# Causal attention in running steps: the mask inside VectorE's maximum and on GpSimd, the last layer norm in 16 pieces

## The chip, the cores and the metric

The kernel runs on one core of one Trainium2 chip. The metric is the device time of one execution in microseconds (us). TensorE (PE) multiplies matrices, VectorE (DVE), ScalarE (ACT) and GpSimd (POOL) work elementwise, SyncE (SP) issues most DMAs. Each engine runs its own instructions in order, and semaphores tie the engines together.

## The reference

Two layers on 8 sequences of 1024 positions with 256 channels, each an attention part and a feed-forward part, with a layer norm behind each of the four. The change touches the attention of the second layer and the last layer norm:

```python
kqv = x @ W_kqv
k, q, v = jnp.split(kqv, 3, axis=-1)               # 16 heads of 16 channels
rel = arange(S)[None, :] - arange(S)[:, None]
score = einsum('bqhd,bkhd->bhqk', q, k) / sqrt(256) + m[head] * rel
score = where(tril(ones((S, S))), score, -inf)
attn = softmax(score, axis=-1)
out = einsum('bhqk,bkhd->bqhd', attn, v)
x = layernorm(x + out)
...
x = layernorm(x + mixture_of_experts_layer(x))     # the end of the program
```

## The kernel before

The program runs stage after stage: a spectral matrix, linear attention with the spectral layer, **causal attention** (`causal_attention`), attention over the sequences at one position, routing, the experts, and **the last layer norm** (`final_norm`).

**Tiling of causal attention.** Eight sequences, each in two halves of 8 heads, each half in two groups of 4 heads. A half has 24 steps, written `STEPS`: (group g, query chunk c of 512, key tile j of 128), with j from 0 to 4c+3, so 12 steps per group. In a step PE makes the scores of one key tile against up to 512 queries for 4 heads (`scores`, L931, keys on the partitions, so transposed), ACT takes their exponential in two pairs of heads (L1011, into `pt`, three buffers), and PE multiplies by the values (`values`, L949, f32, into `av_bank`). Where the key tile crosses the diagonal (8 steps of 12; the widths are then 512, 384, 256 and 128 queries) a second matmul of 128 columns with an identity adds the mask to the bank (L934).

**Row maxima.** The exponent needs each query's maximum first. For a group this takes 48 units, (head, query tile, key chunk): PE computes up to 512 scores with queries on the partitions into a ring of three PSUM banks (L899); where the unit crosses the diagonal (32 units of 48) a matmul of 128 columns adds the mask (L902); DVE reduces the bank to its maximum (`cmax`, L1032) and frees it. The group's maxima (`guard`) are turned by PE (L909), copied by DVE (L1043), split in three bf16 parts by POOL (L1137 to L1143) and brought by two DMAs into three more rows of the queries' operand, so that the score matmul subtracts them.

**Order.** The order is written out by hand. `ring_uses` puts four units of the next half into each of the half's steps, two in each of the last four; a half takes `NS + 2` turns: behind its last step come two turns without scores, in which the last values, the last output and, in every second half, the statistics of the layer norm run (`statistics`, L1065). `values` of a step stand at the end of the next turn. A finished output is copied by ACT (`ot`, L1018), turned by PE through the ring (L915), divided by its sum by DVE (L1051, L1055), and added to the residual by POOL (`add_residual`, L1153), which also normalises (L1170). Ahead of the first step all 96 units of the first half run (`prologue`).

**The last layer norm.** `final_norm` takes one sequence of 1024 rows a turn, eight turns, with two buffers: SP loads 1 MB, DVE makes eight statistics and eight aggregates, POOL four small operations, ACT eight activations, and ACT issues the store. The load of turn n waits for the results of turn n-2.

`ticks` and `pool_ticks` are semaphores that SP and POOL raise between a wait and the instruction behind it, all over the program; nothing waits for them.

## Time and profile before

| | |
|---|---|
| time before, median of 3 runs | 3546.99 us (3542.47 to 3550.38) |
| the profiled execution | 3542.3 us, of which the profiled span is 3540.5 us |
| PE, DVE busy share of the span | 83%, 72% |
| ACT, POOL busy share of the span | 38%, 37% |
| granted clock of PE, mean | 0.893 |
| causal attention | about 700 to 1832 us |
| last layer norm | about 3456 to 3540 us |

Busy time of PE is modelled from pipelined matmuls, so the distance from one start to the next is the surer reading of what a matmul occupies. The span is in stages with different limits, and each stage has to be read by itself.

### The profile page before, as it was taken

What the parts mean: (1) busy time and instruction counts of PE and PEld (TensorE: products, weight loads), DVE (VectorE), ACT (ScalarE), POOL (GpSimd) and SP (SyncE); (2) the same over time, 40 slices, a digit from 0 to 9 for tenths busy, and PEclk for the clock granted to TensorE, in tenths of its full rate; (3) what the DMA queues carried; (4) which work ended last, traced back from release to release, by engine and by line L of the source; (5) the groups of instructions that cost most, each with busy time, mean ns of one, the idle gap of its engine ahead of it and who ended that gap; (6) DMA issues with size and microseconds to landing.
All of it is one profiled execution on the core that took longest, in us unless ns stands there. A gap on an engine that the chain in (4) does not pass through costs nothing. (4 is left out here: it accounts for less than half of the span.)

```text
span 3540.5 us, 49706 instructions
## 1 busy us (share of the span) xinstructions
PE 2932.8 (83%) x17796; PEld 1914.5 (54%) x17796; DVE 2553.1 (72%) x5175; ACT 1362.5 (38%) x2077; POOL 1295.0 (37%) x1288
## 2 busy tenths in 40 slices
PE   5887878689999999999956777534799999999990
PEld 3454444334444444444423545433699999999980
DVE  4788888498788788788717999958666666666643
ACT  2544444246556556555553444310112211221113
POOL 0233222300220220220226887803455555555532
PEclk8999999869999999999977776655899999999995
DMA  2223223354444444444211221220333343333226
GB/s 81 95 95 107 95 104 116 135 91 68 86 80 79 81 84 80 79 83 83 56 50 35 82 84 61 72 73 21 89 71 58 58 70 70 57 59 69 48 28 193
DMA packets 211086, 276.67 MB, mean 78 GB/s; under 512 B 38873, under 2 KB 170586, under 8 KB 207416
## 3 DMA queue, kind: packets, MB, share of 16 engines
q1 hardware_dynamic: 169624, 214.11, 24.3%
q0 software_dynamic: 32896, 51.01, 8.7%
q10 hardware_dynamic: 8320, 8.39, 0.7%
q8 instruction: 141, 2.31, 0.3%
q14 instruction: 105, 0.86, 0.1%
HBM read 164.04 MB, written 109.40 MB: 77 GB/s over the span
## 5 line engine op out<-in xcount | busy, mean ns | idle before, releaser
L1032 DVE TENSOR_REDUCE b_cmax<-b_ring 128x1 f32<-128x512 f32 (+3 forms) x1536 | 773.1, 552 | 178.6 <-PE b_ring L899 139.0
L1011 ACT ACTIVATE b_pt<-b_s 128x1024 f32<-128x1024 f32 (+3 forms) x768 | 607.6, 811 | 439.4 <-PE b_s L934 333.4
L899 PE MATMUL b_ring<-b_aug_k,b_aug_q 108*128 108x512 bf16 (+3 forms) x1536 | 513.5, 343 | 57.2 <-DVE b_aug_k L1118 25.8
L931 PE MATMUL b_s<-b_aug_q,b_aug_k 111*128 111x512 bf16 (+3 forms) x1536 | 496.0, 332 | 2.7 <-ACT b_pt L1011 2.5
L2254 ACT ACTIVATE e_hid<-e_h 128x512 f32<-128x512 f32 x320 | 192.0, 600 | 754.8 <-PE e_h L2212 719.8
L2171 POOL DMA_INDIRECT d_rows_all<-e_out,e_row x160 | 283.5, 1772 | 264.6 <-DVE e_out L2316 228.0
L2226 PE MATMUL e_o<-e_w_high,e_hid_high 128*128 128x256 f32 x1280 | 362.0, 283 | 0.0
L2226 PE MATMUL e_o<-e_w_low,e_hid_high 128*128 128x256 f32 x1280 | 361.6, 283 | 0.0
L2226 PE MATMUL e_o<-e_w_high,e_hid_low 128*128 128x256 f32 x1280 | 358.9, 280 | 0.0
L949 PE MATMUL b_av<-b_pt,b_v 128*32 128x512 f32 (+3 forms) x3072 | 329.6, 501 | 0.0
L1153 POOL TENSOR_TENSOR b_h<-b_xs,b_att 128x256 f32<-128x256 f32 x64 | 46.7, 729 | 763.3 <-DVEq L1058 710.0
L931 PEld LDWEIGHTS b_s<-b_aug_q,b_aug_k 111*128 111x128 bf16 x1536 | 150.3, 98 | 280.4 <-ACT b_pt L1011 222.8
L2316 DVE TENSOR_SCALAR e_out<-e_o,e_weight 128x256 f32<-128x256 f32 x160 | 70.1, 479 | 297.4 <-PE e_o L2226 297.4
L899 PEld LDWEIGHTS b_ring<-b_aug_k,b_aug_q 108*128 108x128 bf16 x1536 | 152.2, 100 | 197.9 <-DVE b_cmax L1032 99.1
L2212 PE MATMUL e_h<-e_xt_high,e_w_high 128*128 128x512 f32 x640 | 257.1, 402 | 0.0
L2212 PE MATMUL e_h<-e_xt_low,e_w_high 128*128 128x512 f32 x640 | 253.8, 397 | 0.0
L2212 PE MATMUL e_h<-e_xt_high,e_w_low 128*128 128x512 f32 x640 | 253.6, 396 | 0.0
L2226 PEld LDWEIGHTS e_o<-e_w_high,e_hid_low 128*128 128x128 f32 x1280 | 243.4, 190 | 0.0
L2226 PEld LDWEIGHTS e_o<-e_w_low,e_hid_high 128*128 128x128 f32 x1280 | 240.3, 188 | 1.7
L2226 PEld LDWEIGHTS e_o<-e_w_high,e_hid_high 128*128 128x128 f32 x1280 | 239.4, 187 | 1.8
L2284 DVE TENSOR_TENSOR e_hid_low<-e_hid,e_hid_high 128x512 fp32r<-128x512 f32 x320 | 222.0, 694 | 24.2 <-issue 0.4
L902 PE MATMUL b_ring<-b_mask,b_eye_b 128*128 128x128 bf16 x1024 | 231.8, 227 | 0.0
(239 smaller groups left out, 5715.6 us busy)
## 6 DMA issues: line engine op xcount, KB each, us to landing
d_split<-a_parts SPq DMA_DIRECT2D x64, 384.0 KB, 2.6
b_aug_q<-d_split SPq DMA_DIRECT2D x192, 128.0 KB, 4.7
b_aug_k<-d_split SPq DMA_DIRECT2D x192, 128.0 KB, 7.3
d_v<-a_vs SPq DMA_DIRECT2D x8, 2048.0 KB, 6.4
b_v<-d_v SPq DMA_DIRECT2D x16, 1024.0 KB, 5.0
e_w_full<-in_w SPq DMA_DIRECT2D x16, 1024.0 KB, 5.8
a_xt<-in_xT SPq DMA_DIRECT2D x8, 1024.0 KB, 7.3
a_xs<-in_x SPq DMA_DIRECT2D x8, 1024.0 KB, 5.4
```

The costliest lines, as they stand in the source:

```text
L899: mm = pe.matmul(bank[:, 0:n_keys], q[0:SCORE_ROWS, hd, t * P:t * P + P], k[0:SCORE_ROWS, hd, 512 * kc:512 * kc + n_keys], start=True, sto ...
L902: mm = pe.matmul(bank[:, n_keys - P:n_keys], eye_b[:, :], mask[:, 0, :], start=False, stop=True)
L931: mm = pe.matmul(bank[:, hh, 0:n], aug["k"][half][0:ROWS, hd, j * P:j * P + P], aug["q"][half][0:ROWS, hd, lo:lo + n], start=True, stop=no ...
L949: mm = pe.matmul(av_bank[hh * VW:hh * VW + VW, lo - 512 * c:512], v[half][:, j, g * G + hh, :], pt[:, k % 3, hh, 0:n], start=(j == 0), sto ...
L1011: act.activation(pt[:, k % 3, 2 * pair:2 * pair + 2, 0:n], s_bank[pair][:, :, 0:n], ACT.Exp).then_inc(exp_done.sem, 1)
L1032: dve.tensor_reduce(cmax[:, g, hd % G, t, kc:kc + 1], ring_bank[at % 3][:, 0:n_keys], AX.X, ALU.max).then_inc(ring_read.sem, 1)
L2171: pool.indirect_dma_start(rows_all, bass.IndirectOffsetOnAxis(ap=row[:, u % RING, a:a + 1], axis=0), out[:, u % 2, a, :], None, bounds_che ...
L2212: mm = pe.matmul(h_bank[n % H_BANKS][:, :], w[:, k, f * P:f * P + P], x[:, u % 2, k, :], start=(m == 0), stop=(m == len(terms) - 1))
L2226: mm = pe.matmul(o_bank[pair][:, (a % 2) * D:(a % 2) * D + D], h[:, u % 2, f, a * P:a * P + P], w[:, f, :], start=(m == 0), stop=(m == len ...
L2254: act.activation(hid[:, n % HID, :], h_bank[n % H_BANKS][:, :], ACT.Gelu).then_inc(gelu_done.sem, 1)
L2284: return dve.tensor_tensor(low, full, high, ALU.subtract)
L2316: ins = dve.tensor_scalar(out[:, u % 2, a, :], o_bank[pair][:, (a % 2) * D:(a % 2) * D + D], weight[:, u % RING, a:a + 1], None, ALU.mult)
```

## The change

Outside `causal_attention` and `final_norm` only the `ticks` go.

In `causal_attention`:

- The 24 steps of a half become one run of 384 steps over all halves (`K_STEPS`), with no turns between halves. Each step has four units of row maxima, always those of the step that lies 19 ahead (`LEAD` 7 and one group of 12). Ahead of the first step run 76 units and one guard.
- The mask matmuls of the row maxima (L902) go. For the 32 diagonal units of a group DVE calls `tensor_tensor_reduce`, which adds a mask tile from SBUF to the bank, writes the sum into the bank and gives the maximum. It is built as two instructions. The 16 other units keep `tensor_reduce`.
- The mask matmuls of the scores (L934) go. Sixteen more rows of the operands, a mask by blocks of 8 keys and queries, make the scores of whole blocks above the diagonal very low; so the 128 queries on the diagonal have a matmul of their own over all 128 rows, and the rest of the width a second one. What is left of the triangle within blocks is set to zero by POOL on the exponentials (`mask_diagonal`, an `affine_select` of 4 x 128 columns), once in each of the 8 diagonal steps of 12. The values of a diagonal step wait for it (`masked`).
- `values` of step k stand at the end of step k+2, where they stood at the end of the turn behind their own; ACT's copy of an output, its turning and its division move back by one step with them.
- Statistics stand two steps behind the output that they need, and the four normalising operations of POOL are spread over four steps. The residual is loaded by SP in two parts.

In `final_norm` there are 16 pieces of 512 rows. All pieces have their own space, the result is written in place, six loads are issued ahead, and SP issues the stores and, behind each, the load of the piece six on. In DRAM each partition's four rows lie together (`(p t) d`), where before they lay 128 rows apart.

```diff
-    MAX_COUNTS = [4] * (NS - 2) + [2] * 4
+    LEAD = 7
+    LAST = K_STEPS + 10
+    def ring_uses(k):
+        gaps = [[] for _ in range(4)]
+        n = k + LEAD + GROUP_STEPS
+        if n // GROUP_STEPS < GROUPS:
+            for gap in range(4):
+                gaps[gap].append(("max", n // GROUP_STEPS, n % GROUP_STEPS * 4 + gap))
...
-                if diagonal:
-                    mm = pe.matmul(bank[:, n_keys - P:n_keys], eye_b[:, :], mask[:, 0, :], start=False, stop=True)
...
-                if diagonal:
-                    mm = pe.matmul(bank[:, hh, 0:P], eye_b[:, :], mask[:, 1, :], start=False, stop=True)
+                if is_diagonal(k):
+                    past = P
+                    mm = pe.matmul(s_bank[pair][:, hh, 0:P], keys, queries[:, 0:P], start=True, stop=True)
+                if past < n:
+                    mm = pe.matmul(s_bank[pair][:, hh, past:n], keys[0:ROWS], queries[0:ROWS, past:n], start=True,
+                                   stop=True)
...
-                    if 1 <= k <= NS:
-                        values(i, half, k - 1)
+                if 2 <= k < K_STEPS + 2:
+                    values(k - 2)
...
+                if n_keys == P * (t + 1) - 512 * kc:
+                    scores = ring_bank[at % 3][:, 0:n_keys]
+                    dve.tensor_tensor_reduce(scores, scores, mask[:, 512 - n_keys:512], 1.0, -3e38, ALU.add, ALU.max,
+                                             cmax[:, g, hd, t, kc:kc + 1]).then_inc(ring_read.sem, 1)
...
+            def mask_diagonal(k):
+                tile = pt[:, k % 3, :, 0:P]
+                pool.wait_ge(exp_done.sem, exp_done.at(k, 1))
+                pool.affine_select(tile, tile, pattern=[[0, G], [1, P]], base=0, channel_multiplier=-1,
+                                   compare_op=ALU.is_ge, fill=0.0).then_inc(masked.sem, 1)
...
@@ final_norm
-                sp.wait_ge(res_done.sem, res_done.at(i, k - 2))
-                sp.dma_start(r[:, k], sequence(rows_all, i, k)).then_inc(r_in[k].sem, 16)
+            for n in range(AHEAD):
+                sp.dma_start(r[:, n], piece(rows_all, n)).then_inc(r_in[n].sem, 16)
+            for n in range(PIECES):
+                sp.wait_ge(res_done.sem, res_done.at(n))
+                sp.dma_start(piece(out, n), r[:, n]).then_inc(res_out.sem, 16)
+                if n + AHEAD < PIECES:
+                    sp.dma_start(r[:, n + AHEAD], piece(rows_all, n + AHEAD)).then_inc(r_in[n % AHEAD].sem, 16)
```

PE, the ninth step of a half (key tile 4 of the second chunk, 512 queries, on the diagonal), before. b_s are the scores, b_ring the row maxima's bank, b_av the values' product:

```order
L931 MATMUL b_s0<-b_aug_q0,b_aug_k0 128x512 [waits b_exp_done]
L899 MATMUL b_ring0<-b_aug_k1,b_aug_q1 128x128 [waits b_ring_read]
L902 MATMUL b_ring0<-b_mask,b_eye_b 128x128
L931 MATMUL b_s0<-b_aug_q0,b_aug_k0 128x512
L899 MATMUL b_ring1<-b_aug_k1,b_aug_q1 128x256 [waits b_ring_read]
L902 MATMUL b_ring1<-b_mask,b_eye_b 128x128
L931 MATMUL b_s1<-b_aug_q0,b_aug_k0 128x512 [waits b_exp_done]
L899 MATMUL b_ring2<-b_aug_k1,b_aug_q1 128x384 [waits b_ring_read]
L902 MATMUL b_ring2<-b_mask,b_eye_b 128x128
```

PE with the change, a step with all of its diagonal parts:

```order
L917 MATMUL b_s<-b_aug_q,b_aug_k 128x128 [waits b_exp_done]
L919 MATMUL b_s<-b_aug_q,b_aug_k 128x384
L879 MATMUL b_ring<-b_aug_k,b_aug_q 128x128 [waits b_ring_read]
L917 MATMUL b_s<-b_aug_q,b_aug_k 128x128
L919 MATMUL b_s<-b_aug_q,b_aug_k 128x384
L879 MATMUL b_ring<-b_aug_k,b_aug_q 128x256 [waits b_ring_read]
L917 MATMUL b_s<-b_aug_q,b_aug_k 128x128 [waits b_exp_done]
L919 MATMUL b_s<-b_aug_q,b_aug_k 128x384
L879 MATMUL b_ring<-b_aug_k,b_aug_q 128x384 [waits b_ring_read]
```

The two mask matmuls of a head and unit are gone, and the width of 512 is split into 128 and 384.

DVE, a stretch of row maxima with the change (before, each of these was one TENSOR_REDUCE of L1032):

```order
L996 TENSOR_REDUCE b_cmax<-b_ring 128x1 [waits b_ring_ready]
L993 ISA b_ring,b_cmax<-b_ring,b_mask 128x128 [waits b_ring_ready]
L993 ISA b_cmax 128x1
L996 TENSOR_REDUCE b_cmax<-b_ring 128x1 [waits b_ring_ready]
L993 ISA b_ring,b_cmax<-b_ring,b_mask 128x256 [waits b_ring_ready]
L993 ISA b_cmax 128x1
```

Each diagonal unit is now a pass over scores and mask and a second instruction that hands out the maximum.

POOL around the normalising of a sequence, before (b_h is the residual sum, b_x3s the normalised row):

```order
L1163 TENSOR_SCALAR b_var<-b_mv 128x4 [waits b_x3_out,b_mv_done]
L1165 TENSOR_TENSOR b_rstd<-b_var,b_neg_half 128x4 [waits b_eps_added]
L1170 TENSOR_SCALAR b_x3s<-b_h,b_mv,b_rstd 128x256 [waits b_rstd_done]
L1170 TENSOR_SCALAR b_x3s<-b_h,b_mv,b_rstd 128x256 x3
L1153 TENSOR_TENSOR b_h<-b_xs,b_att 128x4x64 [waits b_att_done]
```

and with the change:

```order
L1100 AFFINE_SELECT b_pt<-b_pt 128x4x128 [waits b_exp_done] x2
L1117 TENSOR_SCALAR b_var<-b_mv 128x4 [waits b_mv_done]
L1119 TENSOR_TENSOR b_rstd<-b_var,b_neg_half 128x4 [waits b_rstd_step]
L1126 TENSOR_SCALAR b_x3s<-b_h,b_mv,b_rstd 128x256 [waits b_x3_out0,b_rstd_step]
L1100 AFFINE_SELECT b_pt<-b_pt 128x4x128 [waits b_exp_done]
L1126 TENSOR_SCALAR b_x3s<-b_h,b_mv,b_rstd 128x256
L1100 AFFINE_SELECT b_pt<-b_pt 128x4x128 [waits b_exp_done]
```

POOL's new masking stands between the older operations, and the values' matmuls wait for it.

## Rows read from the trace of the kernel before

**Rows 1.** Stretches: window us, length, busy us of PE, PEld, DVE, ACT, POOL, clock, DMA

```profile
722.00:770.10 48.10, 44.22 (x162) 15.52 (x163) 46.45 (x99) 7.04 (x7) 1.39 (x4) 0.50 0.66 103
...
1773.30:1821.00 47.70, 44.03 (x365) 16.02 (x363) 4.79 (x18) 38.33 (x52) 10.42 (x14) 1.00 0.01 2
3458.00:3541.00 83.00, 0.00 (x0) 0.00 (x0) 26.82 (x128) 32.30 (x64) 19.00 (x33) 0.50 0.62 202
```

**Rows 2.** Timeline of ACT, output copies only: start us, length us, what, idle before

```profile
1165.70 0.60 ACT L1018 ACTIVATE b_ot<-b_av 128x512 f32<-128x512 f32 x1 [1.11 <-PE b_av L949]
1184.55 0.60 ACT L1018 ACTIVATE b_ot<-b_av 128x512 f32<-128x512 f32 x1
...
1216.53 0.60 ACT L1018 ACTIVATE b_ot<-b_av 128x512 f32<-128x512 f32 x1
1235.32 0.60 ACT L1018 ACTIVATE b_ot<-b_av 128x512 f32<-128x512 f32 x1 [1.11 <-PE b_av L949]
...
1300.47 0.60 ACT L1018 ACTIVATE b_ot<-b_av 128x512 f32<-128x512 f32 x1 [1.11 <-PE b_av L949]
```

**Rows 3.** Waits, 800 to 1500 us: who waited for whom, us, times, longest

```profile
PEld b_ring L899 <- DVE b_cmax L1032: 46.5, 126, 2.7
```

**Rows 4.** Timeline of PE, pieces of three steps: start us, length us

```profile
1203.52 0.39 PE L931 MATMUL b_s<-b_aug_q,b_aug_k 111*128 111x512 bf16 x1
1203.74 0.22 PE L934 MATMUL b_s<-b_mask,b_eye_b 128*128 128x128 bf16 x1
1203.81 0.22 PE L899 MATMUL b_ring<-b_aug_k,b_aug_q 108*128 108x128 bf16 x1
...
1206.91 0.66 PE L915 MATMUL b_ring<-b_eye,b_ot 128*128 128x128 f32 x4
...
1208.11 1.07 PE L949 MATMUL b_av<-b_pt,b_v 128*32 128x512 f32 x8
1209.11 0.28 PE L931 MATMUL b_s<-b_aug_q,b_aug_k 111*128 111x256 bf16 x1
```

**Rows 5.** Instruction groups by shape, 760 to 1832 us: busy, mean ns, idle before

```profile
L1032 DVE TENSOR_REDUCE b_cmax<-b_ring 128x1 f32<-128x512 f32 x732 | 492.0, 686 | 150.3 <-PE b_ring L899 139.0 <-PE b_ring L902 1.0 <-issue 0.5
...
L1032 DVE TENSOR_REDUCE b_cmax<-b_ring 128x1 f32<-128x384 f32 x243 | 134.1, 552 | 2.9 <-PE b_ring L902 0.7
...
L1032 DVE TENSOR_REDUCE b_cmax<-b_ring 128x1 f32<-128x256 f32 x243 | 101.7, 419 | 6.5 <-PE b_ring L902 0.3
...
L1032 DVE TENSOR_REDUCE b_cmax<-b_ring 128x1 f32<-128x128 f32 x243 | 69.2, 285 | 17.9 <-PE b_ring L902 16.9
...
L1065 DVE BATCH_NORM_STATS2 b_st<-b_h 128x6 f32<-128x256 f32 x64 | 22.4, 412 | 8.9 <-POOL b_h L1153 8.9
```

**Rows 6.** Timeline of DVE round a finished output and a guard

```profile
968.58 0.25 DVE L1051 RECIPROCAL b_rc<-b_ring 128x16 f32<-128x16 f32 x1
...
969.47 1.68 DVE L1032 TENSOR_REDUCE b_cmax<-b_ring 128x1 f32<-128x128 f32 x4
971.07 0.27 DVE L1043 COPY b_g_full<-b_ring 32x128 f32<-32x128 f32 x1
971.48 0.69 DVE L1032 TENSOR_REDUCE b_cmax<-b_ring 128x1 f32<-128x512 f32 x1
```

**Rows 7.** Timeline of DVE, operations with an accumulator in two other stages

```profile
583.00 0.75 DVE L509 SCALAR_TENSOR_TENSOR a_junk<-a_v,a_bv,a_keys 128x512 f32<-128x512 f32 x1
583.67 0.08 DVE L509 DVE_READ_ACCUMULATOR a_junk<-a_v,a_bv,a_keys 128x1 f32 x1
...
2440.02 0.34 DVE L2006 SCALAR_TENSOR_TENSOR s_junk<-s_bank,s_place,s_token 128x128 f32<-128x128 f32 x1
...
2440.28 0.35 DVE L2006 SCALAR_TENSOR_TENSOR s_junk<-s_bank,s_place,s_token 128x128 f32<-128x128 f32 x1
```

**Rows 8.** Instruction groups by shape on POOL, whole span

```profile
L1170 POOL TENSOR_SCALAR b_x3s<-b_h,b_mv,b_rstd 128x256 f32<-128x256 f32 x64 | 77.5, 1223 | 3.4 <-POOL b_rstd L1165 3.4
...
L1153 POOL TENSOR_TENSOR b_h<-b_xs,b_att 128x256 f32<-128x256 f32 x64 | 46.7, 729 | 763.3 <-DVEq L1058 710.0 <-issue 53.3
...
L1335 POOL TENSOR_TENSOR c_prod<-c_qkv 128x512 f32<-128x512 f32 x16 | 23.0, 1460 | 2.3 <-DVE c_sc L1587 2.3
```

**Rows 9.** DMA, 3456 to 3541 us in 40 slices: moved GB/s

```profile
GB/s 0 34 358 360 235 0 0 0 0 111 354 386 364 386 360 13 0 13 224 386 376 293 386 299 0 0 64 295 386 333 344 386 173 0 0 321 172 28 347 118
```

More of the change, by code:

```diff
@@ L709, in causal_attention @@
-    MAX_COUNTS = [4] * (NS - 2) + [2] * 4
-    RING_USES = [ring_uses(more) for more in (False, True)]
-    PROLOGUE_ORDER = [("max", n) for n in range(2 * NM)]
-    PROLOGUE_ORDER.insert(NM + 1, ("guard", 1, 0))
-    ORDER = [[use for gaps in steps for gap in gaps for use in gap] for steps in RING_USES]
-    PROLOGUE_USES, USES = len(PROLOGUE_ORDER), len(ORDER[1])
-    assert USES % 3 == 0
+    HALVES = 2 * N
+    K_STEPS = HALVES * NS
+    GROUP_STEPS = NS // 2
+    GROUPS = 2 * HALVES
+    UNITS = [(hd, t, kc) for hd in range(G) for t in range(NT) for kc in range(1 + (t >= 4))]
@@ L882, in _ @@
+            for c in range(2):
+                sp.wait_ge(x3_out[c].sem, x3_out[c].at(N - 1))
         @block.tensor
@@ new lines, in turn_guard, with turn_output @@
+            def turn_guard(group):
+                pe.wait_ge(guard_done.sem, guard_done.at(group))
+                bank = bank_of(("guard", group))
+                pe.transpose(bank[0:G * NT, 0:P], guard[:, group % 2, :], eye[:, :]).then_inc(ring_ready.sem, 1)
+            def turn_output(n):
+                pe.wait_ge(ot_copied.sem, ot_copied.at(n))
+                bank = bank_of(("out", n))
+                for t in range(4):
+                    mm = pe.transpose(bank[:, t * P:t * P + P], ot[:, t * P:t * P + P], eye[:, :])
+                mm.then_inc(ring_ready.sem, 1)
@@ L923, in scores @@
                 hd = g * G + head
-                diagonal = j >= 4 * c
-                if k % 12 == 0 and head == 0:
-                    pe.wait_ge(guard_in[g].sem, guard_in[g].at(i, half))
-                bank = s_bank[pair]
-                if hh == 0:
-                    pe.wait_ge(exp_done.sem, exp_done.at(i, (half * NS + k - 1) * 2 + pair))
-                mm = pe.matmul(bank[:, hh, 0:n], aug["k"][half][0:ROWS, hd, j * P:j * P + P],
-                               aug["q"][half][0:ROWS, hd, lo:lo + n], start=True, stop=not diagonal)
@@ L987, in _ @@
-            turns(pe, half_turn, prologue)
+            for use in AHEAD:
+                ring_use(use)
+            for k in range(K_STEPS + 3):
+                for gap, uses in enumerate(ring_uses(k)):
+                    if k < K_STEPS:
+                        scores(k, gap)
+                    for use in uses:
+                        ring_use(use)
+                if 2 <= k < K_STEPS + 2:
+                    values(k - 2)
         @block.scalar
         def _(act):
-            act.sem_inc(exp_done.sem, exp_done.start)
@@ L1020, in _ @@
-            turns(act, half_turn)
+            for k in range(K_STEPS + 2):
+                if k < K_STEPS:
+                    g, c, j = step_of(k)
+                    lo, n = width(c, j)
+                    for pair in range(2):
+                        act.wait_ge(s_ready.sem, s_ready.at(k, pair))
+                        if pair == 0 and k >= 3:
+                            act.wait_ge(av_done.sem, av_done.at(k - 3))
+                        act.activation(pt[:, k % 3, 2 * pair:2 * pair + 2, 0:n], s_bank[pair][:, :, 0:n],
+                                       ACT.Exp).then_inc(exp_done.sem, 1)
+                out = output_of(k - 2)
+                if out is not None:
+                    act.wait_ge(av_done.sem, av_done.at(k - 2))
+                    if out >= 1:
+                        act.wait_ge(att_done.sem, att_done.at(out - 1))
+                    act.activation(ot[:, :], av_bank[:, :], ACT.Copy).then_inc(ot_copied.sem, 1)
@@ L2336, in _, with final_norm @@
             copy_out(TURNS - 1, UNITS - 1)
-def final_norm(nc, rows_all, out, ticks, pool_ticks):
+def final_norm(nc, rows_all, out):
+    HALF = NT // 2
+    PIECES = 2 * N
+    AHEAD = 6
     with ExitStack() as ctx:
@@ L2437, in _ @@
[L2437 to L2439 removed]
+            for n in range(PIECES):
+                act.wait_ge(shift_done.sem, shift_done.at(n))
+                for t in range(HALF):
+                    ins = act.activation(r[:, n, t, :], r[:, n, t, :], ACT.Identity, bias=shift[:, n, t:t + 1],
+                                         scale=rstd[:, n, t:t + 1])
+                ins.then_inc(res_done.sem, 1)
```

639 lines of the change are left out of this document (272 added, 367 removed).

## The prediction

> **What bounds the kernel now.** The busy shares of the whole span say little, so I read the stretches first. The change touches two stages. The last layer norm [rows 1] takes 83 us with DVE busy 27, ACT 32 and POOL 19 us: no engine bounds it. Its DMA runs at up to 386 GB/s for a while and then at 0 [rows 9]: with two buffers the loads wait for results, and the results for loads. In causal attention I take the copies of finished outputs as a clock, four in each half. The same copy in two successive halves is 65.15 us apart (1235.32 to 1300.47) or 69.62 us (1165.70 to 1235.32), in turns, while 12 steps in the middle of a half take 31.98 us (1184.55 to 1216.53) [rows 2]. So a half is two times 31.98 plus 1.2 us of turning over, and every second one has 4.5 us more.
>
> Inside the 12 steps I add up starts on PE [rows 4]. A matmul of 512 columns occupies 0.22 us (1203.52 to 1203.74), in proportion for fewer; a mask matmul 0.055 to 0.07; the values of a step at width 512 1.00 us (1208.11 to 1209.11) with about 0.10 ahead of them, at 384, 256 and 128 columns about 0.2 less each time; turning an output about 0.5 (0.66 long with its pipelined end). Scores and row maxima have 18,432 columns each in 12 steps, 7.7 us each; the values 10.6; outputs and guard 1.1; 64 masks 3.5. That is 30.6 of 31.98 us: **PE bounds the steps**, with 1.4 us of waits.
>
> DVE: its maxima last 686, 552, 419 and 285 ns [rows 5], and a run of them overlaps by about 80 ns, so one occupies 0.61, 0.47, 0.34 or 0.20 us. In 12 steps there are 24 of 512 and 8 of each of the others: 22.6 us by unrounded starts. An output costs 0.89 (968.58 to 969.47, two of them), a guard about 0.5 (0.41 from 971.07 to 971.48 and a short maximum) [rows 6], statistics 3.4 us per 48 steps (eight of 412 ns overlapping, and aggregates) [rows 5], 0.85 here. Sum 25.7 us: 80% of the pitch, close behind PE.
>
> **The change part by part.**
> *Masks off PE.* 32 masks on the scores and 32 on the maxima leave per 12 steps, 3.5 us. The split of a diagonal width adds instructions and no columns; in the rows a narrow matmul follows the one ahead at its own width [rows 4], so I give it 0. PE is left with 27.1 us.
>
> *The mask on DVE.* 32 units in 12 steps become an operation with an accumulator. Not in the trace as such. Nearest: a three-operand operation with an accumulator, scores in PSUM, at 512 columns occupies 0.67 us up to its short second part (583.00 to 583.67), against 0.61 for the reduce, and at 128 columns 0.27 with everything (2440.02 to 2440.28), against 0.20 [rows 7, 5]. So +0.07 each, 2.2 us per 12 steps. Bounds: 0, if the plain pass is as short as a reduce and the second part is hidden, and +0.23 if nothing overlaps (0.75 and 0.08 against 0.61). I take +0.07, which both rows give. DVE then has 27.9 us against PE's 27.1: **the bound passes to DVE, and both are nearly full.**
>
> *How two nearly full engines add.* The ring has three banks, less than a step of slack, so I compare them step by step. The maxima repeat by three steps with DVE cost 1.89, 1.89 and 2.43. For the 12 steps of a group, PE: 2.11, 1.90, 2.56, 1.69, 2.32, 1.95, 3.04, 2.75, 2.49, 2.33, 2.33, 1.64; DVE: 1.89, 2.43, 2.78, 1.89, 2.43, 2.39, 2.78, 2.43, 1.89, 1.89, 2.43, 1.89. The larger of each pair sums to 29.0; with the statistics 29.8. I take 30.0 us, 2.50 a step. Below, it cannot be under DVE's 27.9 (2.33 a step). Above, today's 1.4 us of waits on top gives 31.4 (2.62).
>
> *Running steps.* The 1.2 us a half and the extra 4.5 us go. The latter stands where DVE's statistics wait for POOL's sum (8.9 us of idle in all [rows 5]) and PE then for a bank, up to 2.7 us [rows 3]; with the change the statistics stand two steps behind, so that wait is over when they come. What is late next is their own 3.4 us per 48 steps on a full DVE, counted above.
>
> *Ahead and behind.* Today 96 units run ahead in 48.1 us with DVE busy 46.45 [rows 1]; now 76, so 10 us less, and 51 of them cost 0.07 more: -6.4 us. The last 19 steps have no maxima. The last 24 of before take 47.7 us, 1.99 a step [rows 1]; without masks I take 1.85, 35 us.
>
> *Mask on POOL.* Not in the trace: 512 columns of f32. Nearest: a two-input product of 512 at 1.46 us; a two-operation pass of 256 at 1.22, so up to 2.4 for 512 [rows 8]. Below, the sum of 256 columns at 0.73 is the least [rows 8]. I take 1.5. Eight of them with POOL's older work (two sums of 0.73, a guard's split of some 2 us, a quarter of eight normalisings at 1.22 and their roots, about 3) make 12 + 6.5 = 18.5 us in 12 steps: hidden. The values now stand two steps back, so a mask has from the end of its exponential to there about 3.5 us; behind it on PE wait the next scores. Only round the four normalisings does POOL fall behind by 2 or 3 us, once in 24 steps. By the Trainium skill, GPSIMD Engine Reference, section 3.1, a loop over one input can go at 1.8 cycles an element and two inputs cost 2.6; by the first, 512 elements would be 0.77 us, an estimate from that page, and the sum would stay as it is.
>
> *Guard chain.* From its turning to the step that needs it are now 7 steps, 17 us, where there were 11; POOL's split and the two DMAs behind it on SP need some 11. Hidden, with 6 us to spare. SP's twelve operand loads stand five steps ahead of it. The ticks cost nothing that a wait shows: 0, at most 2 us of gain.
>
> *The last layer norm.* 16.8 MB at 386 GB/s are 43.5 us, at the 358 to 360 of the first loads 46.9 [rows 9]. The engines have less: a piece is 2.0 us on ACT (half of 32.3/8), under 2 on DVE, about 2 on POOL, 34 us in all. Two us to the first byte, 2 of idle before the first store, 3 for the last store: 54 of 83 us, **-29** (between -20 and -36).
>
> **The sum.** Causal loop before: 770.1 to 1821, 1050.9 us [rows 1]. After: 365 steps x 2.50 + 35 = 947.7, so -103; ahead -6.4, the longer tail +1.5: **-108**. With -29: -137. Against the profiled execution 3542.3 - 137 = 3405; the median of the runs is 4.7 above that execution, so 3410.
>
> **The rivals.**
> *Better overlap.* DVE alone sets the pace at 2.33 to 2.42 a step: 30 to 62 us less, 3348 to 3380. For it: the ring did keep PE at 96%. Against: half of the steps have 1.1 us of values with no maximum in them, in which three full banks (1.5 us) just run out.
> *A dearer maximum.* At up to +0.23 the DVE sum is 33.0, with a microsecond of waits 34: 2.84 a step, 3534. For it: the sum goes back to PSUM, which no row shows. So 3450 to 3535.
> *Slower: the maximum at half rate.* If the new pass takes two cycles a column, the mean diagonal unit (320 columns) costs 0.33 more again; DVE has 38.6 us, 3.22 a step, +263 us: 3670. The point from which it decides is 34.8 us in 12 steps (2.90 a step), that is +0.29 a unit. By the Trainium skill, Vector Engine (DVE) Microarchitecture Reference, section 7, an operation of this family with two f32 sources in SBUF halves its rate; here one source is in PSUM, and the rows of the other operation show 1.3 ns a column [rows 7], so I give it little.
> *Slower: the mask on POOL.* Above 2.9 us each POOL is over 30 us in 12 steps and sets the pace; above 3.5 the kernel is slower. The rows reach 2.4.
> *The clock.* Ahead of the first step it stands at 0.50 with PE waiting for DVE; in the last half, PE busy 44 of 47.7 us, at 1.00 [rows 1]. With the change PE has 27.1 of 30 us, about as much. A us at half clock costs up to half a us; some tens of them: +10 to 30.
> *The last stage keeps its pace* (loads and stores on one queue, which I have not seen together): 3439.
>
> **How the numbers follow.** Forecast 3410, 3380 to 3450: 0.52. Better overlap: 0.16. Dearer maximum or clock: 0.22, a little of it within 0.2% of before. Half rate 0.06, POOL 0.04. The range that leaves out 2 in 10 is 3350 to 3510. Within 0.2%, what a measurement of this kernel can tell from no change, 0.02; slower 0.10; faster 0.88.
>
> **What would show it.** Output copies 12 steps apart at 30 us, the same in every half, with no 4.5 us more. The new pass about 0.35, 0.48, 0.62 and 0.75 us long for its four widths, its second part 0.08. DVE over 90% busy in the loop, and PE's waits on DVE's maxima grown. The mask on POOL 1.5 us. The last stage 54 us at 350 GB/s or more. The forecast is wrong if the pass overlaps less, if the values wait for POOL, or if the clock dips.

## The result and the profile after

| | before | after |
|---|---|---|
| median of four runs, us | 3548.3 (3542.5 to 3550.4) | 3430.1 (3427.0 to 3431.3) |
| ratio | | 0.9668, 95% interval 0.9651 to 0.9685 |
| span of the profiled execution, us | 3540.5 | 3428.0 |
| causal attention, first to last instruction, us | 1132.9 | 1051.8 |
| of it ahead of the first exponential | 71.7 | 57.1 |
| first to last exponential | 1048.7 | 979.2 |
| behind it | 12.5 | 15.6 |
| last layer norm, first instruction to the end, us | 82.4 | 47.3 |

118 us less by the medians and 112.5 by the profiled spans, against 137 forecast. The causal stage begins 3.1 us later (701.7 against 698.6), and the stages between it and the last one keep their lengths within 2 us, so the difference lies in the two stages, but not in the proportions of the forecast: the causal stage gave 81 us (108 forecast), the last one 35 (29). Within the causal stage the loop, first to last exponential, gave 69.5 us where I had 103, and what stands ahead of it 14.6 where I had 6.4.

Lines of the page of the changed kernel, from its first two parts:

```profile
span 3428.0 us, 47863 instructions
...
PE 2836.6 (83%) x16516; PEld 1831.4 (53%) x16516; DVE 2581.5 (75%) x6198; ACT 1353.8 (39%) x2077; POOL 1440.5 (42%) x1568
...
PEclk8999999869999999999977777655899999999996
```

1280 matmuls are gone, and with the second half of each maximum VectorE has 1023 records more for only 28 us more of work.

The copies of finished outputs, as in [rows 2], in the timeline of ACT:

```profile
1165.00 0.59 ACT L978 ACTIVATE b_ot<-b_av 128x512 f32<-128x512 f32 x1
...
1195.33 0.59 ACT L978 ACTIVATE b_ot<-b_av 128x512 f32<-128x512 f32 x1
...
1225.66 0.59 ACT L978 ACTIVATE b_ot<-b_av 128x512 f32<-128x512 f32 x1
...
1256.92 0.59 ACT L978 ACTIVATE b_ot<-b_av 128x512 f32<-128x512 f32 x1
...
1290.27 0.59 ACT L978 ACTIVATE b_ot<-b_av 128x512 f32<-128x512 f32 x1
```

Twelve steps take 30.33 us, with no extra microsecond where a half begins. I call such a group of 12 steps, with no statistics in it, a quiet group. But two groups in four are longer: here 31.26 and 33.35. Step by step, the group of 31.26 has 0.94 us more at one step, where the first half's statistics stand, and the next one 1.57 us more where the second half's stand. What is left, 1.45 us, is TensorE's clock. Stretches of the trace (window, length, busy us of PE, PEld, DVE, ACT, POOL, clock, DMA): a quiet group, the 365 steps with maxima, two stretches round a statistics burst, the last stage:

```profile
1068.00:1098.30 30.30, 29.16 (x228) 11.90 (x226) 26.66 (x87) 19.57 (x26) 7.90 (x14) 1.00 0.48 90
758.80:1702.30 943.50, 891.76 (x6823) 363.62 (x6820) 832.90 (x2724) 594.93 (x791) 323.75 (x508) 0.99 0.44 83
...
1016.30:1021.20 4.90, 3.12 (x19) 1.21 (x20) 4.35 (x20) 2.54 (x3) 1.81 (x6) 0.86 0.55 202
...
1019.80:1023.20 3.40, 3.40 (x15) 1.81 (x12) 2.26 (x9) 2.02 (x3) 3.00 (x5) 0.50 0.07 19
...
3380.70:3428.00 47.30, 0.00 (x0) 0.00 (x0) 28.09 (x128) 32.74 (x64) 27.36 (x65) 0.50 0.92 355
```

The step from 1016.3 is 4.90 us instead of 2.78. The timeline of DVE there:

```profile
1016.54 1.40 DVE L1036 BATCH_NORM_STATS2 b_st<-b_h 128x6 f32<-128x256 f32 x4
1018.01 0.38 DVE L1039 BATCH_NORM_AGGREGATE b_mv<-b_st 128x2 f32<-128x6 f32 x4
1018.31 0.27 DVE L993 CUSTOM_DVE_ANT_0 b_ring<-b_ring,b_mask 128x128 f32<-128x128 f32 x1
```

And the longest wait of PE between 1016 and 1021 us (us, times, longest):

```profile
PE b_ring L879 <- DVE b_cmax L993: 1.4, 1, 1.4
```

VectorE does 1.8 us of statistics in a row while all three banks are full; TensorE stops for 1.4 us and then runs 3.4 us at 0.50, its lower level of 1.2 GHz. The same pause of 1.4 us (1.65 in the seventh) stands in each of the seven sequences whose steps go on; the dip follows three of them. In the kernel before, the pause at this place was 2.35 us, and a dip of 3.4 or 6.8 us followed it in all seven.

The maxima [rows 5], groups of instructions by shape, 759 to 1743 us:

```profile
L996 DVE TENSOR_REDUCE b_cmax<-b_ring 128x1 f32<-128x512 f32 x488 | 335.8, 688 | 73.0 <-PE b_ring L879 66.1
L993 DVE CUSTOM_DVE_ANT_0 b_ring<-b_ring,b_mask 128x512 f32<-128x512 f32 x243 | 172.6, 710 | 0.0
L993 DVE CUSTOM_DVE_ANT_0 b_ring<-b_ring,b_mask 128x384 f32<-128x384 f32 x243 | 138.3, 569 | 5.3 <-issue 5.3
L993 DVE DVE_READ_ACCUMULATOR2_ANT b_cmax<- 128x1 f32 x972 | 137.6, 142 | 0.0
L993 DVE CUSTOM_DVE_ANT_0 b_ring<-b_ring,b_mask 128x256 f32<-128x256 f32 x243 | 105.9, 436 | 5.3 <-PE b_ring L879 4.2 <-issue 1.1
L993 DVE CUSTOM_DVE_ANT_0 b_ring<-b_ring,b_mask 128x128 f32<-128x128 f32 x243 | 72.2, 297 | 6.2 <-PE b_ring L879 6.2
```

The new pass is 12 to 24 ns longer than the reduction of its width. Its second part takes 142 ns, but the timeline below shows the next pass starting together with it. The mask on GpSimd, beside [rows 8], in the groups by shape of the whole span:

```profile
L1100 POOL TENSOR_SCALAR_AFFINE_SELECT b_pt<-b_pt 128x512 f32<-128x512 f32 x256 | 162.5, 635 | 456.7 <-ACT b_pt L971 456.7
```

The DMA of the last stage, 3379 to 3428 us in 40 slices, beside [rows 9]:

```profile
GB/s 0 0 130 328 405 354 425 421 418 94 374 191 385 311 368 405 398 421 421 421 421 415 415 415 425 421 421 421 415 415 421 425 418 428 415 288 341 94 321 107
```

Why a quiet group takes 30.33 us when PE's own sum is 27.1 shows in a step of only 256 query columns, which takes 3.10 us (1071.98 to 1075.08). First PE, then DVE, from their timelines:

```profile
1071.90 0.22 PE L919 MATMUL b_s<-b_aug_q,b_aug_k 111*128 111x128 bf16 x1
1072.48 0.63 PE L892 MATMUL b_ring<-b_eye,b_ot 128*128 128x128 f32 x4 [0.35 <-DVE b_cmax L993]
```

```profile
1070.51 0.56 DVE L993 CUSTOM_DVE_ANT_0 b_ring<-b_ring,b_mask 128x384 f32<-128x384 f32 x1
1070.98 0.14 DVE L993 DVE_READ_ACCUMULATOR2_ANT b_cmax<- 128x1 f32 x1
1070.98 0.69 DVE L996 TENSOR_REDUCE b_cmax<-b_ring 128x1 f32<-128x512 f32 x1
1071.59 0.69 DVE L993 CUSTOM_DVE_ANT_0 b_ring<-b_ring,b_mask 128x512 f32<-128x512 f32 x1
```

Here TensorE has little to do of its own, but VectorE is behind with maxima of 384, 512 and 512 keys handed over in the step ahead. TensorE finds no free bank for the output's turning and stands, and VectorE's next work is late with it. In other steps it is VectorE that waits (66 us in the row of the plain reductions).

### The profile page after: what moved, and what is told of

The parts are those of the page before. It is cut to its first block and busy times, and to the rows that moved or that the text cites. A ratio compares the mean times of both kernels' runs of the same rounds, so it can differ in the third digit from the quotient of the medians.

```text
span 3428.0 us, 47863 instructions
## 1 busy us (share of the span) xinstructions
PE 2836.6 (83%) x16516; PEld 1831.4 (53%) x16516; DVE 2581.5 (75%) x6198; ACT 1353.8 (39%) x2077; POOL 1440.5 (42%) x1568
## 5 line engine op out<-in xcount | busy, mean ns | idle before, releaser
L879 PE MATMUL b_ring<-b_aug_k,b_aug_q 108*128 108x512 bf16 (+3 forms) x1536 | 502.5, 339 | 60.0 <-DMA b_aug_k<-d_split 23.7
L993 DVE CUSTOM_DVE_ANT_0 b_ring<-b_ring,b_mask 128x128 f32<-128x128 f32 (+3 forms) x1024 | 489.7, 503 | 17.0 <-PE b_ring L879 10.6
L996 DVE TENSOR_REDUCE b_cmax<-b_ring 128x1 f32<-128x512 f32 x512 | 352.3, 688 | 73.0 <-PE b_ring L879 66.1
L919 PE MATMUL b_s<-b_aug_q,b_aug_k 111*128 111x512 bf16 (+3 forms) x1280 | 393.2, 320 | 1.0 <-ACT b_pt L971 0.8
L2106 POOL DMA_INDIRECT d_rows_all<-e_out,e_row x160 | 264.9, 1655 | 286.0 <-DVE e_out L2251 249.4
L1100 POOL TENSOR_SCALAR_AFFINE_SELECT b_pt<-b_pt 128x512 f32<-128x512 f32 x256 | 162.5, 635 | 456.7 <-ACT b_pt L971 456.7
L917 PE MATMUL b_s<-b_aug_q,b_aug_k 128*128 128x128 bf16 x1024 | 216.5, 223 | 0.9 <-ACT b_pt L971 0.6
```

The source lines that it names most:

```text
L879: pe.matmul(bank[:, 0:n_keys], q[0:SCORE_ROWS, hd, t * P:t * P + P], k[0:SCORE_ROWS, hd, 512 * kc:512 * kc + n_keys], start=True, stop=Tru ...
L917: mm = pe.matmul(s_bank[pair][:, hh, 0:P], keys, queries[:, 0:P], start=True, stop=True)
L919: mm = pe.matmul(s_bank[pair][:, hh, past:n], keys[0:ROWS], queries[0:ROWS, past:n], start=True, stop=True)
L993: dve.tensor_tensor_reduce(scores, scores, mask[:, 512 - n_keys:512], 1.0, -3e38, ALU.add, ALU.max, cmax[:, g, hd, t, kc:kc + 1]).then_inc ...
L996: dve.tensor_reduce(cmax[:, g, hd, t, kc:kc + 1], ring_bank[at % 3][:, 0:n_keys], AX.X, ALU.max).then_inc(ring_read.sem, 1)
L2106: pool.indirect_dma_start(rows_all, bass.IndirectOffsetOnAxis(ap=row[:, u % RING, a:a + 1], axis=0), out[:, u % 2, a, :], None, bounds_che ...
```

## The experiments

In these comparisons the kernel before ran at 3545 to 3547 us, and at 3548 beside the changed kernel, so the medians can be set side by side with 3430.1 of the changed kernel, to some 3 us.

### The two parts apart

The last stage of the kernel before in the changed kernel:

```diff
-            return dram[n * HALF * P:(n + 1) * HALF * P, :].rearrange("(p t) d -> p t d", p=P)
+            return dram[bass.ds((i * 2 + k) * S, S), :].rearrange("(t p) d -> p t d", p=P)
...
-            for n in range(AHEAD):
-                sp.dma_start(r[:, n], piece(rows_all, n)).then_inc(r_in[n].sem, 16)
...
+                sp.wait_ge(res_done.sem, res_done.at(i, k - 2))
+                sp.dma_start(r[:, k], sequence(rows_all, i, k)).then_inc(r_in[k].sem, 16)
```

> The changed kernel with the last layer of the kernel before (its own loop of eight sequences, loads and stores of rows 128 apart). The traces put the last layer at 82.4 us before and 47.3 us after, from its first instruction to the end of the span, while everything ahead of it ended earlier by the same amount in both. Theory (the two parts of the change are independent): 3430 + 35 = 3465 us, 3460 to 3470, and the causal stage keeps its 1051.8 us. Rival (part of the 35 us is time that the shorter causal stage gave, for example because the loads of the last layer no longer collide with late stores): under 25 us, below 3455.

3462.0 us (3457.6 to 3463.4), 0.9756 of before (0.9740 to 0.9772): +31.9 by medians, 33.7 by the spans (3461.7 and 3428.0). The steps of the causal stage are the same, 30.33 us in a quiet group. The parts are independent; the medians make the last stage a little less than the trace's 35.

### Which masks cost what

Maxima's masks back on TensorE:

```diff
+                diagonal = n_keys == P * (t + 1) - 512 * kc
+                mm = pe.matmul(bank[:, 0:n_keys], ..., stop=not diagonal)
+                if diagonal:
+                    mm = pe.matmul(bank[:, n_keys - P:n_keys], eye_b[:, :], mask_b[:, :], start=False, stop=True)
...
-                    dve.tensor_tensor_reduce(scores, scores, mask[:, 512 - n_keys:512], ...)
+                    dve.tensor_reduce(cmax[:, g, hd, t, kc:kc + 1], ring_bank[at % 3][:, 0:n_keys], AX.X, ALU.max)
```

> The changed kernel with the 32 row-maximum masks of every 12 steps back on TensorE as matmuls of 128 columns and the plain reduction on VectorE; the scores' masks stay on GpSimd. It adds 32 x 0.055 = 1.76 us of TensorE to 12 steps (32 groups of 12 steps: 56 us) and takes 32 x 0.01 to 0.02 = 0.3 to 0.6 us from VectorE. Theory (TensorE's own queue, with the ring's waits in it, sets the pace): most of the 56 us comes through, 3430 + 40 to 54, so about 3477 us, and a quiet group of 12 steps goes from 30.33 to about 31.8 us. Rival (the pace of 2.585 us a step is VectorE's: 25 of 30 us busy plus what its order forces): the masks fit into the 3.6 us in which TensorE waits, and the time rises by 0 to 15 us, to below 3445.

3443.2 us (3440.3 to 3448.3), 0.9712 (0.9696 to 0.9728): +13.2, the rival's number. Of 56 us more of TensorE a quarter came through, with what the plain reductions give back on VectorE already taken off. A quiet group, in the columns of the stretches above (so in all fences of stretches below):

```profile
1071.20:1102.20 31.00, 30.48 (x261) 13.95 (x259) 25.59 (x55) 19.67 (x27) 7.89 (x14) 1.00 0.48 88
```

With both the mask matmuls and the new pass:

> As the run with the masks on TensorE, but VectorE keeps the accumulating maximum with the mask too, so the mask is added twice (the results are the same but for rounding). Against that run it tells what the accumulating maximum costs beside the plain reduction; against the changed kernel, what the 32 mask matmuls of 12 steps cost alone. Theory (the trace: the next instruction of VectorE starts 0.01 to 0.02 us later than behind a plain reduction, and the bank comes free about 0.07 us later, at the end of the accumulator's read): 0 to 15 us above the run with plain reductions, about +6, so about 3483 us. Rival (my prediction's price, +0.07 us of VectorE for each of 32 maxima in 12 steps, 72 us in all, with VectorE on the path): 40 us or more above it, over 3515.

3456.9 us (3455.2 to 3457.6), 0.9744 (0.9728 to 0.9761): +13.7 above the plain reductions. 32 groups of 32 passes, so the new pass costs **0.013 us**, not 0.07. The starts in the traces say much the same of the engine itself: where nothing waits, a pass of 384 columns occupies 0.47 to 0.48 us, as the reduction of before did, and one of 512 columns 0.61 to 0.65 for 0.61. The mask matmuls, alone against the changed kernel, cost 26.8 of their 56 us: half, so they did not all fit into waits as the rival had it.

The same edit, alone, on the kernel before:

> The kernel before with only this changed: the row maximum of a diagonal unit adds the mask within VectorE's accumulating maximum, and the 32 mask matmuls of the maxima in 12 steps go; the scores' masks stay on TensorE and the order of steps stays. Theory (TensorE sets the pace of the steps): 3548 minus most of 56 us, 3548 - 45 = 3503 us, 3493 to 3515. Rival (the kernel before is held by the longer chain of a half, its statistics and turning in a row, and the masks fit into waits): 3548 - 0 to 20 us, over 3528.

3523.8 us (3514.2 to 3526.8), 0.9927 (0.9908 to 0.9945): -22.6, between the two theories. A quiet group there goes from 31.98 to 30.81 us.

The scores' masks back on TensorE, the select gone from GpSimd:

```diff
-                if is_diagonal(k):
-                    past = P
-                    mm = pe.matmul(s_bank[pair][:, hh, 0:P], keys, queries[:, 0:P], start=True, stop=True)
-                if past < n:
-                    mm = pe.matmul(s_bank[pair][:, hh, past:n], keys[0:ROWS], queries[0:ROWS, past:n], ...)
+                mm = pe.matmul(s_bank[pair][:, hh, 0:n], keys[0:ROWS], queries[0:ROWS, 0:n], ...)
+                if is_diagonal(k):
+                    mm = pe.matmul(s_bank[pair][:, hh, 0:P], eye_b[:, :], mask_s[:, :], start=False, stop=True)
...
-                if k < K_STEPS and is_diagonal(k):
-                    mask_diagonal(k)
```

> The changed kernel with the masks of the scores back on TensorE (32 matmuls of 128 columns in 12 steps, one scores matmul of 512 columns in place of 128 and 384) and no select on GpSimd; the maxima keep VectorE's new pass. It adds 32 x 0.055 = 1.76 us of TensorE to 12 steps, 56 us in all. The first runs have shown that of the 56 us of the maxima's masks only 27 come through (3456.9 against 3430), since TensorE waits for VectorE's banks with the rest. Theory (the same holds for any work of TensorE in this loop): 3430 + 27 = 3457, 3447 to 3467. Rival 1 (these masks lie on the chain scores, exponential, values, and none of it is absorbed): 3430 + 50 = 3480 or more. Rival 2 (the select and the wait for it had cost what the mask matmuls cost): 3430 to 3437.

3444.6 us (3443.4 to 3447.3), 0.9714 (0.9698 to 0.9730): +14.5, half of what I expected and not rival 2 either. In the last 19 steps, which have no maxima, 48 masks cost 1.73 us, about 0.04 each instead of 0.055; why not all of it is open. The split of the width, which this run takes back, is not the reason: where TensorE is not held up, a head's scores of 512 queries on the diagonal occupy 0.28 us with the mask matmul and 0.22 split, as much as 512 columns off the diagonal. Behind the last exponential the run without the select is 2.8 us shorter (12.7 us for 15.6).

Both kinds back on TensorE (this run and the one above also have a drain on GpSimd ahead of its residual sum):

> The changed kernel with the masks of the scores and of the maxima back on TensorE (64 matmuls of 128 columns in 12 steps, 3.5 us), plain reductions on VectorE, no select on GpSimd: what is left of the change is the running order of the steps over the halves and the new last layer. Each kind of mask alone cost 13 to 14.5 us. Theory (TensorE and VectorE share the pace, and the second 1.76 us finds less idle time of TensorE than the first, which came through by 0.6 us in 12 steps): quiet groups of 31.9 to 32.3 us, 3430 + 35 to 55, about 3475 us. Rival (it adds up: VectorE sets the pace and both fit): 3430 + 28 = 3458 or less. Either way it is under the 3512 us that the kernel before would have with the new last layer, and the difference is what the running order gives.

3468.9 us (3467.1 to 3472.2), 0.9784 (0.9767 to 0.9800): +38.8, more than 13.2 + 14.5. A quiet group and the 365 steps:

```profile
1081.50:1113.50 32.00, 31.77 (x269) 14.81 (x266) 25.87 (x55) 19.80 (x27) 2.85 (x6) 1.00 0.46 85
758.40:1743.70 985.30, 965.25 (x8039) 447.08 (x8036) 805.64 (x1753) 600.61 (x791) 170.78 (x264) 1.00 0.42 79
```

Here TensorE is busy 31.77 of 32.00 us: full. In the changed kernel it is busy 29.16 of 30.30, with only the maxima's masks on it 30.48 of 31.0. So the first 1.76 us taken off TensorE in 12 steps give 0.8 by the medians (24 to 26 us in all) and 1.0 in a quiet group, the second 0.4 to 0.5 (13 to 14.5) and 0.6 to 0.7.

That makes the balance of the 118 us: **last stage 32 to 35; running order of steps 46** (3547 - 32 = 3515 against 3468.9; it is what is left, with the shorter start of the stage, the later values and the spread normalising in it, which no run separates); **all 64 masks of 12 steps 39**.

### Single waits

A step has four gaps, 0 to 3, one behind the scores of each head; row maxima, guard and outputs stand in them.

The statistics spread, one bn_stats in each of gaps 1 and 3 of two steps, the aggregates two steps on:

```diff
-                for c in range(2):
-                    if k >= 44 + 8 * c and (k - 44 - 8 * c) % (2 * NS) == 0:
-                        statistics((k - 44 - 8 * c) // (2 * NS), c)
+                    for c in range(2):
+                        at = (k - 44 - 8 * c) % (2 * NS)
...
+                            if at < 2 and gap in (1, 3):
+                                statistics(i, c, 2 * at + gap // 2)
+                            if at == 2 and gap == 1:
+                                statistics(i, c, 4)
```

> The changed kernel with the four bn_stats of a half of h3 put one each into gaps 1 and 3 of two steps, and their four bn_aggr two steps later, in place of all of it in a row at one step; GpSimd's normalising moves two steps later. The trace of the changed kernel shows 0.94 and 1.57 us longer steps where the statistics stand (once each per sequence, 8 sequences: 20 us), and 4 to 5 us more where TensorE's clock was at its lower level right behind such a stall. Theory (a burst of VectorE that three banks can't bridge): -15 to -22 us, about 3412 us, and the same step lengths in every group of 12. Rival (VectorE's work is on the path wherever it stands, and 1.9 us of statistics a sequence only moves): -8 us or less, 3422 to 3430.

3418.0 us (3414.2 to 3419.1), 0.9638 (0.9622 to 0.9654): -12.0. The 365 steps:

```profile
756.60:1688.40 931.80, 889.68 (x6823) 360.09 (x6820) 829.87 (x2724) 594.88 (x791) 324.18 (x508) 1.00 0.46 84
```

In a sequence the steps round the statistics are now longer by 0.44, 0.48 and 0.49 us, 1.4 instead of 2.5 (1.7 in two sequences of seven). So the burst was worth a little under half of the longer steps, and the work itself is on the path with the rest. The clock stays at 1.00, which is 4.4 us for the three dips. But that is not shown to come from the spreading: the run without drains below keeps the burst and all seven pauses of 1.4 us, and has no dip either.

The guard turned later:

```diff
-            gaps[1].insert(0, ("guard", (k + LEAD) // GROUP_STEPS))
+            gaps[3].insert(0, ("guard", (k + LEAD) // GROUP_STEPS))
```

> The changed kernel with the guard's transpose in gap 3 of its step in place of gap 1, so that VectorE's maximum over the two key halves is done before TensorE's queue comes to it. The trace shows TensorE idle there for 0.55 us in every 12 steps (28 times in 850 us, the wait named is VectorE's guard maximum). Theory (a wait at the head of TensorE's queue costs its own length): 31 x 0.4 to 0.55 = -12 to -17 us, about 3415 us. Rival (VectorE is as much behind as TensorE waits, so the wait only moves to the next ring bank): -4 us or less, 3426 to 3430.

3415.2 us (3413.4 to 3420.7), 0.9628 (0.9612 to 0.9644): -14.9 by the medians, -9.3 by the spans (3418.7 and 3428.0). The quiet group is 0.32 us shorter (30.01), 10 us in all, and the profiled execution has one dip of the clock instead of three. So of 0.55 us of wait at the head of TensorE's queue a little more than half came back; the size of my estimate held by the medians alone.

The drains behind the two copies:

```diff
-                dve.drain()
-                dve.sem_inc(guard_copied.sem, 1)
...
-                dve.drain()
-                dve.sem_inc(att_done.sem, 1)
```

> The changed kernel with VectorE's drain and separate semaphore increment taken away behind the copy of the guard and behind the output's multiply; GpSimd and ScalarE wait for the ring's own semaphore of the same instruction. Five such pairs go in 24 steps (two guards, three to four outputs). Theory: VectorE frees the next bank 0.05 to 0.15 us earlier each time, of which about half comes through: -3 to -8 us, about 3425 us. Rival (VectorE's drains lie in its idle time): no change, 3428 to 3432.

3421.5 us (3417.5 to 3423.6), 0.9646 (0.9630 to 0.9662): -8.6, more than I expected. One step of every 12 is 0.19 us shorter, where an output is turned, 6 us in all; in the profiled execution the absent dips are 4.4 more.

The three together:

> The changed kernel with the statistics spread, the guard turned two gaps later and the drains behind the ring's two copies taken away, all together. Alone they gave -12.0, -14.9 and -8.6 us. Theory (three separate stalls at different steps of the group, as the step lengths of each run show: steps 9 and 5 of every fourth group, step 5 and step 3): they add up, -33 to -37 us, about 3395 us. Rival (a stall taken away makes the next bank late): -20 us or less, over 3410.

3399.4 us (3398.6 to 3401.2), 0.9588 (0.9572 to 0.9604): -30.7 of 35.5, a little under my -33. They nearly add. A quiet group takes 29.77 us (not 29.57, as the expectation of the last run below has it).

### The order of the maxima

```diff
-    UNITS = [(hd, t, kc) for hd in range(G) for t in range(NT) for kc in range(1 + (t >= 4))]
+    ORDER = [2, 3, 5, 5, 5, 5, 5, 4, 2, 4, 5, 2,
+             4, 5, 5, 3, 2, 4, 5, 2, 1, 5, 5, 1,
+             1, 5, 4, 4, 1, 3, 5, 4, 1, 3, 2, 5,
+             3, 5, 2, 1, 1, 5, 4, 3, 3, 3, 1, 2]
...
+                kinds[5 if t >= 4 and kc == 0 else t + 1 - 4 * kc].append((hd, t, kc))
+    UNITS = [kinds[n].pop(0) for n in ORDER]
```

Each number is a unit's width in tiles of 128 keys, 5 a full width off the diagonal.

> The changed kernel with another order of the 48 row-maximum units of a group, and nothing else: the same matmuls and maxima, but the long maxima (512 keys) stand where TensorE's steps are long and the short ones where they are short. In the changed kernel the four units of a step have 1280, 1408 and 1920 keys in turn, whatever the step; in the new order the three longest steps of TensorE have 1664 to 2048 and the shortest 1152 to 1280. Theory (the 3.6 us of 12 steps in which TensorE waits, and VectorE's idle time of 4 us in the same 12, come from steps in which now the one and now the other engine has more to do than three banks can level out): following both queues with the durations of the rows gives 29.8 us for the order of the changed kernel (30.33 measured) and 27.7 us for the new one, so 31 x 2.1 = -65 us, about 3365 us, 3350 to 3385. Rival (the waits belong to single dependencies, guard, outputs, statistics, and the order of the units matters little): 3420 or more.

3370.6 us (3365.0 to 3371.9), 0.9499 (0.9484 to 0.9515): **-59.4 us with not one instruction more or less.** A quiet group and the 365 steps:

```profile
1052.50:1080.80 28.30, 28.23 (x227) 11.91 (x226) 26.40 (x88) 19.63 (x26) 7.91 (x14) 1.00 0.55 96
763.30:1645.50 882.20, 862.25 (x6824) 363.63 (x6822) 824.75 (x2731) 596.76 (x791) 324.44 (x508) 1.00 0.47 89
```

The step of 3.10 us above is 2.51 here. So most of the missing microseconds were not in the size of any operation, but in long maxima standing in short steps. One single wait went with them: a short maximum now stands last before the guard, and TensorE's pauses for the guard, 10.7 us in 28 groups of the changed kernel, are gone. By the run with the guard turned later that is some 10 of the 59 us.

All of it in one kernel, with the output turned in gap 3 and an order fitted to that program:

```diff
-            gaps[2].insert(0, ("out", output_of(k - 3)))
+            gaps[3].insert(0, ("out", output_of(k - 3)))
```

> The three small edits together (statistics spread, guard turned in gap 3, no drains behind the ring's copies), the output turned in gap 3 too, and an order of the 48 units fitted to that program in the same way as in the run with another order. Quiet groups of 12 steps took 30.33 us in the changed kernel, 29.57 with the three edits and 28.3 with the other order. Theory (VectorE and TensorE can both be kept near their own sums, 26 and 27.1 us, once the long maxima stand in long steps and no single wait stands at the head of TensorE's queue): 27.8 to 28.1 us a group, 31 x 1.6 = 49 us under the run with the three edits, about 3350 us, 3340 to 3358. Rival (the gain of the order and that of the edits are the same idle time): no better than the other order alone plus the 12 us of the statistics, 3358 to 3371.

3341.9 us (3340.7 to 3348.3), 0.9429 (0.9416 to 0.9442): 88 us under the changed kernel, 8 better than I expected.

```profile
1043.50:1071.30 27.80, 27.80 (x228) 11.92 (x226) 26.40 (x87) 19.32 (x26) 7.95 (x14) 1.00 0.53 98
762.20:1619.00 856.80, 852.22 (x6824) 360.79 (x6823) 817.91 (x2730) 588.40 (x791) 325.30 (x508) 1.00 0.49 92
```

TensorE is busy in the whole of the group and 99.5% of the 365 steps, VectorE 95%. Little is left here but less work.

## Why the prediction came out as it did

The time fell in the range, 20 us above the forecast, but that closeness is partly two errors against each other.

**The step that failed: how two nearly full engines add.** I took the larger of PE's and DVE's cost in each step: 29.0 us, with statistics 29.8, taken as 30.0. With the price of the new pass as measured, that same working gives 27.9 and, with statistics, 28.7; the trace has 30.33 in a quiet group and 31.02 on average (943.5 us / 365 steps x 12). So it fell short by 2.3 us in 12 steps, 71 us in the loop, and the pass priced too dear, with the rounding up to 30.0, hid a little more than half of it. The larger of two sums supposes that each step begins with both engines level. Three banks are less than the four maxima of a step, so the lag of one step (VectorE behind with 384, 512, 512 keys) is paid in the next. The run with another order, which changes nothing but that, gives 59 us back, some 10 of them the wait for the guard.

A smaller part is PE's own sum, 27.1 us. I had 7.7 us each for the 18,432 columns of scores and of maxima, where my own row of 0.22 us for 512 columns gives 7.9. The last run bounds the sum from above: its quiet group of 27.8 us has TensorE busy throughout. So up to 0.7 us was work that I had too small.

**The mask on DVE** was mis-sized: +0.07 for +0.013. I took the price from other operations, one of which is 0.75 us long at 512 columns; the new pass is 0.71 there, near the reduction's 0.69, and the next instruction mostly starts together with its second part. That is close to the lower of my bounds, 0 to +0.23. The rival at half rate did not occur: 710 ns for 512 columns against 688. By the Trainium skill, Vector Engine (DVE) Microarchitecture Reference, section 7, an operation of this family with two f32 sources in SBUF halves its throughput; here one source was in PSUM. The kernel before has such an operation with both f32 sources in SBUF and an accumulator, and it is not at half rate either, so for this chip the measurement decides (groups of DVE instructions, 300 to 600 us):

```profile
L505 DVE SCALAR_TENSOR_TENSOR a_keys<-a_e_t,a_r_t 128x512 f32<-128x512 f32 x16 | 11.1, 693 | 1.2
```

**Masks off PE**: the 3.5 us in 12 steps were about right as work. As a gain, the larger of the two sums took a quiet group from 31.98 to 29.0; it is 31.94 with all masks on TensorE and 30.33 without, half of that, and 39 us in the whole kernel, since PE ends up waiting. And the "bound passes to DVE": it does not quite. VectorE is busy 88% of the 365 steps, not the 90 I named, and TensorE 95%; with the units in another order the same two engines need 59 us less, so neither alone bounds the loop.

**Running steps.** The 1.2 us a half went, as said. Of the 4.5 us, a good half came back in another form: 0.94 + 1.57 us a sequence, and the clock. The wait for GpSimd's sum is gone, as I wrote. For the statistics I had 0.8 us in 12 steps, 3.2 a sequence; 2.5 and the dips (4.35 us in seven sequences) make 3.1. The size came out, by another way than I had it: VectorE's work was not simply added to a full engine, it stopped TensorE behind three full banks.

**Ahead and behind.** -14.6 instead of -6.4: 76 units take 38.7 us to the first exponential where 96 took 48.4 (0.51 and 0.50 a unit), so the pass's price falls out again, and the first maximum also comes 4.9 us earlier in the stage, which I had not looked for. From the first exponential of the 366th step to the last one it is 35.6 us, where my 35 was to reach 2 us further. The tail is 3.1 longer, not 1.5: there the values do wait for GpSimd, which has two of the last selects between its normalisings (first one row of the page, then from the timeline of 1742 to 1757 us).

```profile
L938 PE MATMUL b_av<-b_pt,b_v 128*32 128x512 f32 (+3 forms) x3072 | 327.4, 498 | 2.6 <-POOL b_pt L1100 2.6
```

```profile
1741.69 2.42 POOL L1126 TENSOR_SCALAR b_x3s<-b_h,b_mv,b_rstd 128x256 f32<-128x256 f32 x2
1741.75 0.43 PE L938 MATMUL b_av<-b_pt,b_v 128*32 128x128 f32 x8 [1.16 <-POOL b_pt L1100]
```

**Mask on POOL**: 0.635 us, not 1.5, and under the lower bound of 0.73 too. Hidden, as forecast, but for the 2.6 us at the end. By the Trainium skill, GPSIMD Engine Reference, section 3.1, a tight loop takes 1.8 cycles an element in the best case, 0.77 us for 512 elements as an estimate from that page: the trace lies under it, and far from the 1.46 us of my row of two inputs.

**The last stage** ran at 415 to 428 GB/s in most slices of its second half where I took 386, the most in the rows of before: 16.8 MB in 47.3 us, the mean in its row 355. The same bytes went in 4608 packets instead of 16640, since a partition takes four consecutive rows. By the Trainium skill, DMA: Bandwidth & Descriptors, "Where 436 GB/s comes from", one core's share of the HBM, some 358 GB/s, binds between HBM and SBUF, and the ports have a ceiling of 435. The traces do not agree with the first, before (386) or after (428); both stay under the second. Whether the larger packets or the loads and stores in turn on one queue did it was not tried.

**The clock** cost 1.45 us in each of three places, 4.4 in all, not 10 to 30.

## What to carry to other kernels

When two engines hand work over through a few buffers and both are near full, add up their work per step, look at the steps where the one's long pieces meet the other's short ones, and reorder there first: 59 us came from a list of 48 numbers, four times what any single edit gave. Taking work off the engine that seems to bound did not pay in full even where it was busy to the last tenth: at 31.8 of 32.0 us the first 1.76 us of masks gave about half of themselves, the second 1.76, at 30.4 of 31.0, a quarter to a third, net of what took their place. And a burst of 1.8 us on the consumer stops the producer for 1.4, so spread it.

## What the hardware showed that I had not expected

- The read of the accumulator behind the new pass is 142 ns long, and in most cases (543 of 636 without a wait) the next maximum starts together with it. The whole operation costs 0.013 us more than a plain reduction by the difference of two runs.
- A VectorE operation with two f32 sources in SBUF and an accumulator takes 693 ns for 512 columns, as long as a plain reduction of 512.
- GpSimd's select on 512 f32 columns takes 635 ns, less than its sum of 256 columns (727 ns).
- The same TensorE pause of 1.4 us was followed by 3.4 us at 0.50 in three sequences of seven and by nothing in four, with the same steps ahead; in the run without drains, with the same pause, by nothing in all seven. What decides between them I have not found. The pause of 2.35 us of the kernel before was followed by a dip every time.
- Loads and stores together moved up to 428 GB/s in this stage.
